# Way down of an expert network: gelu's high half times both halves of w2 in one matmul

**Profile.** One profiled execution on the slowest core, in us unless ns is written; L12 is line 12 of the kernel. 1 busy time (PEld: TensorE's weight loads), 2 busy tenths in 40 slices (PEclk: granted clock), 3 DMA queues, 4 the chain that ended last, 5 costly groups with the idle time before them and its releaser, 6 DMA issues.

```text
span 675.4 us, 14117 instructions
## 1 busy us (share of the span) xinstructions
PE 638.6 (95%) x4614; PEld 372.7 (55%) x4614; DVE 540.6 (80%) x958; ACT 443.8 (66%) x537; POOL 420.4 (62%) x492
## 2 busy tenths in 40 slices
PE   3788999999999999999999999999999998999995
PEld 2635555556554565556545655565556454554795
DVE  5875979797889889897989797979797878765355
ACT  2405686867577767767777677676867576577644
POOL 7478635888547764686368636864659695617303
PEclk9758999999999999999999999999999999999998
DMA  9336125252618171917182614651271512004112
GB/s 246 54 100 55 39 40 62 73 91 35 86 30 137 27 93 27 134 33 93 27 112 55 83 37 82 86 54 54 60 95 40 126 27 47 28 2 99 30 50 52
DMA packets 82440, 45.62 MB, mean 68 GB/s; under 512 B 65394, under 2 KB 75698, under 8 KB 82410
## 3 DMA queue, kind: packets, MB, share of 16 engines
q1 hardware_dynamic: 81400, 44.32, 38.3%
q0 software_dynamic: 448, 0.80, 0.4%
q10 hardware_dynamic: 562, 0.10, 0.1%
HBM read 29.19 MB, written 2.52 MB: 47 GB/s over the span
## 4 chain that ended last, share of the span: by engine, by line
PE 61%; POOL 14%; DVE 7%; DMA 7%; issue 6%; ACT 2%; SPq 2%; POOLq 1%; DVEq 0%; ACTq 0%
PE S L1413 22%; PE A L1433 21%; PE X L1472 9%; DVE PP L1092 2%; DMA S<-Af 2%; POOL z_lo L536 2%; DMA zTh<-z_hi 2%; POOL An L540 2%; PE A L1357 1%; POOL zf L521 1%; POOL zf L516 1%; DMA raw<-ctx_dram 1%; DMA Rb<-r_scratch 1%; POOL z_hi L530 1%; DVE mx L1158 1%
## 5 line engine op out<-in xcount | busy, mean ns | idle before, releaser
L811 ACT ACTIVATE S<-S,mb 125x896 f32<-125x896 f32 x192 | 187.7, 977 | 158.7 <-PE S L1413 156.5
L1092 DVE TENSOR_TENSOR PP<-S,PP 125x896 f16<-125x896 f32 x192 | 208.1, 1084 | 56.3 <-ACT PP L816 56.1
L1158 DVE TENSOR_REDUCE mx<-X 128x1 f32<-128x500 f32 x336 | 215.3, 670 | 25.4 <-PE X L1472 19.2
L1433 PE MATMUL A<-PP,z_hi 125*128 125x448 f16 x768 | 207.8, 352 | 0.1
L816 ACT ACTIVATE PP<-S 125x896 f16<-125x896 f32 x192 | 175.7, 915 | 5.6
L1472 PE MATMUL X<-zTh,qh 128*128 128x500 f16 x336 | 130.7, 394 | 10.3 <-DVE mx L1158 6.6
L1433 PE MATMUL A<-PP,z_lo 125*128 125x448 f16 x384 | 123.6, 352 | 0.0
L1433 PEld LDWEIGHTS A<-PP,z_hi 125*128 125x128 f16 x768 | 75.0, 98 | 70.1 <-DVE PP L1092 0.6
L1413 PE MATMUL S<-qh,zTh 128*128 128x448 f16 x384 | 104.1, 352 | 2.5 <-DVE PP L1092 2.5
L1413 PE MATMUL S<-qh,zTl 128*128 128x448 f16 x384 | 104.0, 352 | 0.0
L1413 PE MATMUL S<-ql,zTh 128*128 128x448 f16 x384 | 103.9, 352 | 0.0
(11 more groups left out here) (246 smaller groups left out, 917.1 us busy)
## 6 DMA issues: line engine op xcount, KB each, us to landing
raw<-ctx_dram SPq DMA_DIRECT2D x14, 750.0 KB
Rb<-r_scratch SPq DMA_DIRECT2D x16, 448.0 KB, 3.6
wst<-in_w_dram SPq DMA_DIRECT2D x16, 256.0 KB
w<-in_w_dram SPq DMA_DIRECT2D x8, 256.0 KB
raw<-ctx_dram SPq DMA_DIRECT2D x2, 672.0 KB
early<-in_Wkv_dram SPq DMA_DIRECT2D x2, 512.0 KB, 9.3
xs_scratch<-Wo_s SPq DMA_DIRECT2D x1, 784.0 KB, 5.9
ys_scratch<-raw SPq DMA_DIRECT2D x3, 224.0 KB, 2.5
```

Source lines behind the costliest of these rows:

```text
L811: act.activation(s, s, ACT.Exp, bias=mb[:, p, c:c + 1]).then_inc(e_done, 1)
L1092: dve.tensor_tensor(Pl[:, k, :].rearrange("p (a r) -> p a r", a=2), S[0:CK, 2 * (c % 2):2 * (c % 2) + 2, 0:HR], Ph[:, k, :].rearrange("p ( ...
L1158: dve.reduce_max(mx4[:, np_].rearrange("q k t -> q (k t)")[:, j:j + 1], X[:, j % 2, 0:KB], AX).then_inc(mx_red, 1)
L1433: ins = mm(A[:, a, 0:HR], z[:, p, c, :], q[:, k, a * HR:(a + 1) * HR], start=(c == 0 and n < 2), stop=(c == NC - 1 and n >= 4))
```

**Timings so far.**

| what | us |
|---|---|
| time, median of 3 runs (range) | 675.62 (674.7 to 676.4) |
| the profiled execution: its own time / its span in the trace | 677.5 / 675.4 |
| PE (TensorE) busy over the span | 638.6 |
| DVE (VectorE) busy over the span | 540.6 |
| first and last way down of a sorted unit, start | 628.7 / 655.3 |
| mean of one VectorE reduce of 128x500 fp32 from PSUM | 0.670 |
| last store of y (112 KB), from issue to landing | 3.3 |
| GpSimd's first gather of y, start | 660.45 |

**Computes.**

```python
scores = jnp.einsum('bsh,he->bse', x, wr) + br
expert_id = jnp.argmax(scores, axis=-1)
h = jnp.einsum('bsh,ehf->ebsf', x, w1) + b1[:, None, None, :]
h = jax.nn.gelu(h, approximate=False)
y = jnp.einsum('ebsf,efh->ebsh', h, w2) + b2[:, None, None, :]
one_hot = jax.nn.one_hot(expert_id, E, dtype=x.dtype)
out = jnp.einsum('ebsh,bse->bsh', y, one_hot)
```

**Change tried.** The two halves of all weights, wh and wl, become one tensor wa, the halves 16 KB apart in each partition. For the sorted units, gelu's high half is multiplied with both halves of w2 by one matmul of 256 columns into two neighbouring 128-column pieces of PSUM; gelu's low half and the bias go to the first piece. A bank then holds two units instead of four, three banks are used in turn, and VectorE adds the two pieces with a reduce, every two units. The last 112 tokens keep the old way down.

```diff
-        wh = sb("wh", [128, E, 2, F], fp16)
-        wl = sb("wl", [128, E, 2, F], fp16)
+        wa = sb("wa", [128, 2, E, 2, F], fp16)
+        wh, wl = wa[:, 0], wa[:, 1]
...
-        Y_BANKS = (A[0:TT, 0, :], A[0:TT, 1, :], X[0:TT, 0, :], A[0:TT, 0, :])
+        Y_BANKS = (A[0:TT, 0, :], A[0:TT, 1, :], X[0:TT, 0, :])
...
-                sp.wait_ge(ev_done, g + 1)
+                sp.wait_ge(ev_done, min(2 * g + 2, NU // 2))
                 sp.dma_start(ys_v[:, js, :], ysl[:, js, :]).then_inc(ys_out, 16)
...
             def empty(g):
-                n = min(4, NU - 4 * g)
-                bank = Y_BANKS[g]
-                dve.wait_ge(ye_ready, 4 * g + n)
-                dve.tensor_copy(ysl[:, 4 * g:4 * g + n, :].rearrange("p j d -> p (j d)"),
-                                bank[:, 0:n * D]).then_inc(ev_done, 1)
+                y = Y_BANKS[g % 3].rearrange("p (u a d) -> p u d a", a=2, d=D)
+                dve.wait_ge(ye_ready, 2 * g + 2)
+                dve.tensor_reduce(ysl[:, 2 * g:2 * g + 2, :], y, AX, ALU.add).then_inc(ev_done, 1)
...
                 if u == U_Y + 2:
...
-                    empty(0)
...
-                if u == 9:
-                    empty(1)
+                if u >= 5 and u % 2 == 1:
+                    empty((u - 5) // 2)
...
-            empty(2)
-            empty(3)
+            empty(NU // 2 - 2)
+            empty(NU // 2 - 1)
...
             def down(u, at):
                 if u < NU:
-                    y = Y_BANKS[u // 4]
-                    y = y[:, (u % 4) * D:(u % 4 + 1) * D]
-                    sel = selw[:, u, :]
+                    g = u // 2
+                    y = Y_BANKS[g % 3][:, (u % 2) * 2 * D:(u % 2 + 1) * 2 * D]
...
-                    if u == 12:
-                        pe.wait_ge(ev_done, 1)
+                    if u >= 6 and u % 2 == 0:
+                        pe.wait_ge(ev_done, g - 2)
+                    pe.wait_ge(gl_done, u + 1)
+                    for f in range(FC):
+                        gs, ws = slice(f * TT, (f + 1) * TT), bass.ds(at + F + f * D, D)
+                        if f == FC - 1:
+                            mm(y[:, 0:D], selw[:, u, :], b2hl[:, :], start=False, stop=False)
+                            mm(y[:, 0:D], gl[:, u % 4, gs], wh_v[:, ws], start=False, stop=False)
+                        ins = mm(y, gh[:, u % 4, gs], wa_v[:, :, ws], start=(f == 0), stop=(f == FC - 1))
+                        if f < FC - 1:
+                            mm(y[:, 0:D], gl[:, u % 4, gs], wh_v[:, ws], start=False, stop=False)
+                    ins.then_inc(ye_ready, 1)
+                    return
```

More of the change, by code:

```diff
@@ L565, in split_expert @@
                 hi, lo = (v[:, e2 // 2].rearrange("p a f -> p (a f)") if isinstance(e2, int) else
-                          v[:, :, :, :].rearrange("p e a f -> p (e a f)")[:, bass.ds(e2 * F, 2 * F)] for v in (wh, wl))
+                          v.rearrange("p e a f -> p (e a f)")[:, bass.ds(e2 * F, 2 * F)] for v in (wh, wl))
                 ch.link(pool.tensor_tensor(w[:, 0:F], w[:, 0:F], w0[:, :], ALU.subtract))
@@ L1558, in _ @@
             at = []
-            wh_v, wl_v = (v[:, :, :, :].rearrange("p e a f -> p (e a f)") for v in (wh, wl))
+            wa_v = wa[:, :, :, :, :].rearrange("p h e a f -> p h (e a f)")
+            wh_v, wl_v = wa_v[:, 0], wa_v[:, 1]
             def up(u, at):
@@ L1594, in down @@
                     if e < 2:
-                        pe.wait_ge(ev_done, e + 2)
+                        pe.wait_ge(ev_done, e + 5)
                     else:
```

**Effect.** The edit hardly moved the run time (-0.4%).

Over 22 runs of each kernel, the changed kernel took 672.86 us in the median (670.84 to 677.71) and the kernel before 676.31 us (674.04 to 681.78): a ratio of 0.996 with a 95% interval of 0.9945 to 0.9975, which is 1.7 to 3.7 us less. The profiled execution after took 674.39 us with a span of 671.9 us.

The account below looks back on a forecast made before the run. TensorE's instruction stream was taken to bound the sorted units: 675.6 - 3.5 (units) + 0.26 (last reduce) - 0.3 (store) gives about 672.0 us, range 670.3 to 674.2.

Parts of the forecast that it names:

- TensorE's stream bounds the units: Sorted units, 625 to 657 us: TensorE's stream sets the pace, so time taken out reaches the end nearly in full.
- the gap between 0.24 us per block: Way down: three matmuls take 0.24 us per block against 0.17 at fixed addresses; the difference is address arithmetic, not columns.
- Its list of what is saved: Per 128-block, four of 13 matmuls with weight loads go, and probably one 32 ns register operation for the low half's address.
- The mis-sized term: Way down of the sorted units: 0.07 us saved per block, 0.29 us per unit.
- only unit 7: Unit 7, its instructions queued up behind the projection, already runs at 0.17 us per block and gains nothing.
- 13 units of 0.29 less 0.3: Sorted units: 13 units save 3.8 us, less 0.3 us for addresses that may not be shared.
- The emptying: Last emptying: a reduce of 512 elements, about 0.68 us, replaces a 0.42 us copy, adding 0.26 us to the path.
- not two, as forecast: VectorE in the sorted units: two more reduces, which stay hidden because VectorE waits for ScalarE there.
- The store: End of the sorted units: the second to last store leaves earlier and may disturb the last less, about 0.3 us back.
- The strongest rival: Way down: w2's halves stream at half speed, 0.28 us per block, ending at about 678 us; slower overall had 0.06.

**Why the prediction was right.**

The forecast was 672.0 us, within 670.3 to 674.2, faster; measured were 672.86 us and 0.996 of the time before (interval 0.9945 to 0.9975). The mechanism was right; that the number came so close was partly luck, since two errors of the sum cancelled.

The main cause: the sorted units ran at the pace of TensorE's instruction stream, and what was slow in it were the operations that compute a matmul's address from a register. The change needs 12 of them per unit instead of 16, because the wide matmul starts at the high half's address and the low half needs none of its own. That took a unit from 2.05 to 1.62 us. With the kernel before and only those four operations taken away (13 narrow matmuls in every way down) a unit took 1.58 us and the kernel 0.9933 of the time before; with the change and four such operations put back (9 matmuls, 4 of them wide) it took 2.14 us and 1.0032.

The pace of a unit is read on VectorE, which computes the low half of gelu once per unit. Point by point:

- The forecast said that TensorE's stream bounds the units and that time taken out there reaches the end. That is right for the units: from the low half of unit 0 to the last emptying 28.49 us became 24.99.
- It said that the gap between 0.24 us per block (the matmuls of 128 hidden values in a way down) at register addresses and 0.17 at fixed ones is address arithmetic and not columns. That is right, and stronger than said. With the way down at fixed addresses the kernel before ran a unit in 1.34 us, close to its columns' time of 1.32 (13 matmuls of a way down in 0.73 us, 12 of a way up in 0.59). The granted clock was 1.00, the level of 2.4 GHz, over the six units that are read in each of the seven traces, so none of this is the clock. The Trainium skill, "TensorE: Matmul & The Clock Gate", section "Wait — 56ns, not 53.3ns?", gives about 56 ns from one matmul of 128 columns to the next at that clock; the trace agrees, with 0.056 us in the projection and in the way down at fixed addresses.
- Its list of what is saved named four matmuls, four weight loads and "probably" four operations in one breath. Only the operations count: 21 or 25 matmuls made no difference, neither with 16 operations per unit (2.14 and 2.14 us) nor with 8 (1.33 and 1.34).
- The mis-sized term was the saving: 0.07 us per block, 0.29 us per unit. Measured before the projection: 0.42 us per unit (2.53 us over six). The block that was read, 0.24 us, was a short one: the four of that way down took 1.10 us, 0.275 each. Over the units 0 to 5 the way down fell from 1.12 to 0.79 us in the mean, and the way up, which the forecast left as it was, from 0.91 to 0.83 with as many operations as before. That the way up gains because the stream runs ahead while the columns are the slower side, and so starts it with instructions in hand, would fit, but no run shows it alone.
- The missed term, which took that surplus back: TensorE arrived at the projection of the last attention output before GpSimd had normalised it (GpSimd itself had waited 6.4 us for a transfer). The wait was nothing before and 0.64 us after. That this is a wall was shown by going on: with the way down of the changed kernel at fixed addresses, six units took another 1.76 us less, but the wait grew to 2.5 us, and the projection began 12.05 us after the low half of unit 0 where the changed kernel began it after 12.15 and the kernel before after 14.13. The time was 0.9969 of that before, no better than the change's. What the units ahead of the projection still save is lost; only those behind it have something to give.
- Behind the projection the forecast took out only unit 7, whose instructions were queued already. In the two traces unit 8 gains nothing either: 0.07 us came off from the low half of unit 9 to that of unit 11, which spans the ways down of units 7 and 8. So 2.53 us over six units, less 0.59 at the projection, plus 0.07 and 1.49 behind it make 3.50 us, where the forecast had 13 units of 0.29 less 0.3, also 3.5: the right sum from a gain per unit that was too small and a loss that was not seen.
- The emptying: the last reduce took 0.68 us where the copy took 0.42, as forecast. It also started 0.2 us late, behind the reduce before it: the last wide matmul, started at 651.84, took 0.27 us, and the reduce started at 652.33. The change has three emptyings more (seven instead of four) and not two, as forecast; they stay hidden all the same, since with the way down at fixed addresses a unit took 1.33 us with the reduces and 1.34 without.
- The store: 0.3 us were taken off because the second to last store would leave earlier and disturb the last one less. No run shows this term. The last store landed in 2.2 us instead of 3.3, but it was issued only 0.59 us behind the one before it (652.45 and 653.04), where the two had been 1.11 us apart (655.80 and 656.91). In the other profiled kernels it took 3.4, 2.2 and 2.0 us with the stores of the change and 2.1 and 3.9 with the old ones. So the 0.78 us that the profile shows there cannot be put down to the change.
- The strongest rival, that the two halves of w2, 16 KB apart, stream at half speed, did not come about. A wide matmul took 0.11 us to the next start, two times 0.056.

A cost that the forecast did not see may lie in the layout. With both halves of the weights in one tensor, the address of a low half came from an operation of 46 ns instead of one of 32. At equal counts (25 matmuls, 16 operations) a unit took 2.14 us with the joint tensor and 2.05 without, and with 12 operations 1.62 against 1.58. The sizes fit the longer operations (8 and 4 of them per unit, 14 ns each), but these kernels differ in their banks and emptying too, and no run changed the layout alone.

**What to carry to other kernels.**

Where a matmul's address comes from a register, count address operations before matmuls or columns: compare the pitch of the loop with the same matmuls at fixed addresses in the same trace (here 0.24 against 0.17 us per block, seen before anything was changed), and take the mean over several turns of the loop (here 0.275) and not one. If they differ, let neighbouring operands share one computed address, as one wide access or by using the same address twice. And before counting on a shorter loop, look for the next wait in it: here a chain on GpSimd, done 0.64 us after TensorE came for it, capped the gain for the first half of the units.

**What the runs showed of the hardware.**

- An address operation that the profile lists with 32 or 46 ns cost 0.12 to 0.13 us of TensorE's pace when the stream was the limit, about three to four times its listed time: four of 32 ns taken out of the kernel before brought 0.47 us per unit (2.05 less 1.58), four of 46 ns added to the change cost 0.52 (2.14 less 1.62). The Trainium skill, "Advanced Engine Details and Errata", section "Sequencer Loop", says that the sequencer runs control instructions itself in microcode while engine instructions can be queued meanwhile. The runs fit that insofar as matmuls queued around such operations cost nothing more; the listed duration doesn't hold the whole price.
- The sum is not linear over the range: from 12 to 8 operations a unit only fell from 1.58 to 1.34 us, because there the columns (1.32 us) take over.
- An idle TensorE can cost more than the wait. With the kernel before and its way down at fixed addresses, TensorE stood idle for 3.7 us before the projection; in that execution the granted clock was then 0.50, the level of 1.2 GHz, from 642 to 646 us, and three matmuls of the projection took 0.36 us instead of 0.17.
